# Ten tables looked up in place of eight in a DLRM tower: 64 gathers, four banks, a row buffer for each tile

**Profiler page.** How to read it: one execution, slowest core, us unless ns; L and a number is a source line. 1 busy time by engine, 2 the same in 40 slices (tenths; PEclk the granted TensorE clock), 3 DMA queues, 4 the chain that set the end, 5 groups by cost and what they waited for, 6 DMA issues and landing times.

```text
span 127.7 us, 3365 instructions
## 1 busy us (share of the span) xinstructions
PE 95.5 (75%) x1474; PEld 79.6 (62%) x1474; DVE 52.4 (41%) x104; ACT 50.9 (40%) x83; POOL 81.8 (64%) x79
## 2 busy tenths in 40 slices
PE   6959291799979998693199699348586994677992
PEld 3536280677847886482199597357466984567891
DVE  1389938407999692233401044401030152014211
ACT  4375894548829931036311063122016112403120
POOL 2288977978888897878777878777778787000000
PEclk9999999769999999999657999995555599689999
DMA  1999987382097995212121212121212121000000
GB/s 52 258 277 283 248 237 217 80 246 62 21 266 217 224 282 167 67 46 62 41 59 49 65 48 62 41 51 51 64 49 60 42 67 41 21 5 5 0 0 0
DMA packets 6686, 13.20 MB, mean 103 GB/s; under 512 B 1863, under 2 KB 2889, under 8 KB 6672
## 3 DMA queue, kind: packets, MB, share of 16 engines
q1 hardware_dynamic: 4224, 8.01, 23.2%
q0 software_dynamic: 2304, 4.72, 13.8%
q10 hardware_dynamic: 144, 0.26, 0.8%
HBM read 12.98 MB, written 0.00 MB: 102 GB/s over the span
## 4 chain that ended last, share of the span: by engine, by line
POOL 53%; PE 18%; issue 18%; DMA 8%; POOLq 1%; DVE 1%
POOL rows L270 53%; PE h_full_ps L402 6%; PE gram_ps L356 5%; DMA rows<-in_tbl,ids_sb 4%; DMA ids_sb<-in_ids_gathered 4%; PE h_ps L323 2%; PE last_bank_ps L323 1%; PE last_bank_ps L311 1%; POOLq L74 1%; PE h_ps L333 1%; PE pairs_ps L311 1%; PE h_full_ps L343 1%; DVE h_t L569 0%; PE pairs_ps L382 0%; DVE y L575 0%
## 5 line engine op out<-in xcount | busy, mean ns | idle before, releaser
L270 POOL DMA_INDIRECT rows<-in_tbl,ids_sb x72 | 81.1, 1126 | 25.8 <-issue 21.3
L549 DVE TENSOR_SCALAR one_hot<-lookup_ids,row_number 125x512 fp32r<-125x512 int32 x52 | 21.6, 487 | 7.5 <-PE h_full_ps L294 3.8
L356 PE MATMUL gram_ps<-feats 128*32 128x27 f32 x1024 | 14.8, 209 | 6.3 <-issue 5.1
L290 PE MATMUL h_full_ps<-one_hot,table_high 125*128 125x512 f32 x64 | 18.5, 413 | 0.0
L356 PEld LDWEIGHTS gram_ps<-feats 128*32 128x32 f32 x1024 | 12.8, 125 | 8.8 <-issue 7.8
L294 PE MATMUL h_full_ps<-one_hot,table_low 125*128 125x512 f32 x64 | 18.1, 407 | 0.0
L198 ACT COPY feats<-pairs_ps 128x512 f32<-128x512 f32 x8 | 8.4, 1047 | 23.5 <-PE pairs_ps L311 23.5
L402 PE MATMUL h_full_ps<-pairs_t,w_pairs_sb 117*128 117x128 f32 x96 | 15.3, 321 | 0.0
L294 PEld LDWEIGHTS h_full_ps<-one_hot,table_low 125*128 125x128 f32 x64 | 12.9, 201 | 3.0
L402 PEld LDWEIGHTS h_full_ps<-pairs_t,w_pairs_sb 117*128 117x128 f32 x96 | 14.5, 236 | 0.2 <-issue 0.2
L290 PEld LDWEIGHTS h_full_ps<-one_hot,table_high 125*128 125x128 f32 x64 | 11.9, 193 | 2.3
(11 more groups left out here) (44 smaller groups left out, 87.9 us busy)
## 6 DMA issues: line engine op xcount, KB each, us to landing
table<-in_tbl SPq DMA_DIRECT2D x8, 448.0 KB
lookup_ids<-in_ids_looked_up SPq DMA_DIRECT2D x7, 256.0 KB, 4.5
rows<-in_tbl,ids_sb POOLq DMA_INDIRECT x72, 2.7
w_pairs_sb<-in_w_pairs SPq DMA_DIRECT2D x1, 702.0 KB
w_sb<-in_W_top SPq DMA_DIRECT2D x1, 512.0 KB
w_dense_sb<-in_w_dense SPq DMA_DIRECT2D x1, 512.0 KB
table<-in_tbl SPq DMA_DIRECT2D x8, 52.0 KB
lookup_ids<-in_ids_looked_up ACTq DMA_DIRECT2D x1, 256.0 KB, 4.4
```

The costliest lines, as they stand in the source:

```text
L270: nc.gpsimd.indirect_dma_start(out=rows[place][:, slot, :], out_offset=None, in_=gathered_tables[slot], in_offset=bass.IndirectOffsetOnAxi ...
L290: nc.tensor.matmul(lookup_ps[j % 2], table_high[j % SPLIT_BUFFERS][:, c * DIM:(c + 1) * DIM], one_hot[j % 2][c][:, :], start=(c == 0), sto ...
L356: last = nc.tensor.matmul(gram_ps[SLOTS * s:SLOTS * (s + 1), i, 0:FEATS], feats[:, i, s, :], feats[:, i, s, 0:FEATS], start=True, stop=Tru ...
L549: nc.vector.tensor_scalar(one_hot[j % 2][c][:, :], lookup_ids[0:LOOKUP_PARTS, j, :], row_number[0:LOOKUP_PARTS, c:c + 1], None, ALU.is_equ ...
```

**Timings so far.**

| what | before |
|---|---|
| time, median of 3 runs | 129.16 us (128.73 to 130.38) |
| time of the profiled execution | 129.51 us |
| span of the profiled execution | 127.7 us |
| PE busy (matmul) | 95.5 us (75%) |
| GpSimd busy | 81.8 us (64%) |
| VectorE busy | 52.4 us (41%) |
| ScalarE busy | 50.9 us (40%) |
| mean granted TensorE clock | 0.88 |
| moved by DMA | 13.20 MB |

**Computes.**

```python
e = jnp.stack([tbl_0[ids[:, 0]], tbl_1[ids[:, 1]], ..., tbl_25[ids[:, 25]]], axis=1)
sd = jnp.einsum('bfd,bd->bf', e, r_dense_features)
ss = jnp.einsum('bfd,bgd->bfg', e, e)
pairs = ss[:, iu, ju]                     # iu, ju = triu_indices(26, k=1)
h = jnp.concatenate([r_dense_features, sd, pairs, r_dense_features], axis=1)
h = jnp.maximum(h @ W_top1 + b_top1, 0.0)
h = jnp.maximum(h @ W_top2 + b_top2, 0.0)
y = h @ W_top3
```

**Patch.** Two of the tables of 1,250 rows are looked up as well, in ten chunks of 125 rows each, so ten look-ups of 84 chunks stand in place of eight of 64. VectorE makes 69 one-hot matrices in place of 52 and ScalarE 15 in place of 12. 16 tables are left to gather: 64 gathers, four full banks for each tile. Each tile has its own row buffer, and no gather waits for a transpose. The first tile's banks are transposed behind look-ups 1, 2, 4 and 6. The PSUM bank of the fifth row bank now holds half of the second layer's sums.

```diff
-LOOKUPS = 8
-LOOKED_UP = [f for f in range(FIELDS) if TABLE_ROWS[f] == min(TABLE_ROWS)][:LOOKUPS]
+LOOKUPS = 10
+LOOKED_UP = sorted(range(FIELDS), key=lambda f: TABLE_ROWS[f])[:LOOKUPS]
...
-LOOKUP_CHUNKS = 8
-LOOKUP_PARTS = min(TABLE_ROWS) // LOOKUP_CHUNKS
-
-DVE_CHUNKS = [7 if j % 2 else 6 for j in range(LOOKUPS)]
-ACT_CHUNKS = [LOOKUP_CHUNKS - chunks for chunks in DVE_CHUNKS]
+LOOKUP_PARTS = 125
+CHUNKS_OF = [TABLE_ROWS[f] // LOOKUP_PARTS for f in LOOKED_UP]
+LOOKUP_CHUNKS = max(CHUNKS_OF)
...
+DVE_CHUNKS = [chunks - (1 if j % 2 else 2) for j, chunks in enumerate(CHUNKS_OF)]
+ACT_CHUNKS = [CHUNKS_OF[j] - chunks for j, chunks in enumerate(DVE_CHUNKS)]
...
+BANKS_AFTER = {1: 0, 2: 1, 4: 2, 6: 3}
...
-        rows = [sb(f"rows{place}", [128, GATHERS, DIM]) for place in range(PLACES)]
+        rows = [sb(f"rows{t}", [128, GATHERS, DIM]) for t in range(TILES)]
...
-        last_bank_ps = pb("last_bank_ps", [128, PER_BANK, TILE])
-        h2_ps = pb("h2_ps", [128, 512])
+        h2_ps = pb("h2_ps", [128, 2, 512])
...
-        second_ps = [h2_ps[:, 0:TILE], last_bank_ps[:, PER_BANK - 1, :]]
-        score_ps = h2_ps[0:1, TILE:2 * TILE]
+        second_ps = [h2_ps[:, c, 0:TILE] for c in range(J2)]
+        score_ps = h2_ps[0:1, 0, TILE:2 * TILE]
...
             for t in range(TILES):
-                place = min(t, PLACES - 1)
                 for bank in range(ROW_BANKS):
-
-                    if t >= PLACES:
-                        pool.wait_ge(bank_transposed, (t - 1) * ROW_BANKS + bank + 1)
-                        pool.nop(nofuse=True)
                     for slot in slots_of(bank):
                         ids_column = t * GATHERS + slot
                         nc.gpsimd.indirect_dma_start(
-                            out=rows[place][:, slot, :], out_offset=None, in_=gathered_tables[slot],
+                            out=rows[t][:, slot, :], out_offset=None, in_=gathered_tables[slot],
                             in_offset=bass.IndirectOffsetOnAxis(ap=ids_sb[:, ids_column:ids_column + 1], axis=0),
-                        ).then_inc(gathered[place][bank], 16)
+                        ).then_inc(gathered[t][bank], 16)
...
             for j in range(LOOKUPS):
                 look_up(j)
-                if j < ROW_BANKS:
-                    transpose_bank(0, 0, j)
-            for bank in range(LOOKUPS, ROW_BANKS):
-                transpose_bank(0, 0, bank)
+                if j in BANKS_AFTER:
+                    transpose_bank(0, BANKS_AFTER[j])
```

More of the change, by code:

```diff
@@ L9 @@
               1000, 1000, 1250, 1000, 1000, 12500, 1000, 12500, 12500, 1250, 12500, 1250, 1250]
-LOOKUPS = 8
-LOOKED_UP = [f for f in range(FIELDS) if TABLE_ROWS[f] == min(TABLE_ROWS)][:LOOKUPS]
+LOOKUPS = 10
+LOOKED_UP = sorted(range(FIELDS), key=lambda f: TABLE_ROWS[f])[:LOOKUPS]
 GATHERED = [f for f in range(FIELDS) if f not in LOOKED_UP]
 GATHERS = len(GATHERED)
-LOOKUP_CHUNKS = 8
-LOOKUP_PARTS = min(TABLE_ROWS) // LOOKUP_CHUNKS
-DVE_CHUNKS = [7 if j % 2 else 6 for j in range(LOOKUPS)]
-ACT_CHUNKS = [LOOKUP_CHUNKS - chunks for chunks in DVE_CHUNKS]
+LOOKUP_PARTS = 125
+CHUNKS_OF = [TABLE_ROWS[f] // LOOKUP_PARTS for f in LOOKED_UP]
+LOOKUP_CHUNKS = max(CHUNKS_OF)
+CHUNK_COUNTS = sorted(set(CHUNKS_OF))
+CHUNKS_IN_ALL = sum(CHUNK_COUNTS)
+FIRST_ROW_NUMBER = [sum(CHUNK_COUNTS[:CHUNK_COUNTS.index(chunks)]) for chunks in CHUNKS_OF]
+DVE_CHUNKS = [chunks - (1 if j % 2 else 2) for j, chunks in enumerate(CHUNKS_OF)]
+ACT_CHUNKS = [CHUNKS_OF[j] - chunks for j, chunks in enumerate(DVE_CHUNKS)]
 DVE_CHUNKS_BEFORE = [sum(DVE_CHUNKS[:j]) for j in range(LOOKUPS)]
@@ L39 @@
 LATE_BANKS = 3
-PLACES = 3
+assert GATHERS == ROW_BANKS * PER_BANK
 TABLE_BUFFERS = 2
@@ L84, in dlrm_tower @@
         ids_sb = sb("ids_sb", [128, TILES * GATHERS], i32)
-        rows = [sb(f"rows{place}", [128, GATHERS, DIM]) for place in range(PLACES)]
+        rows = [sb(f"rows{t}", [128, GATHERS, DIM]) for t in range(TILES)]
         dense_rows = sb("dense_rows", [128, TILES, DIM])
         lookup_ids = sb("lookup_ids", [128, LOOKUPS, BATCH], i32)
-        row_number_i = sb("row_number_i", [128, LOOKUP_CHUNKS], i32)
-        row_number = sb("row_number", [128, LOOKUP_CHUNKS])
-        minus_row_number = sb("minus_row_number", [128, LOOKUP_CHUNKS])
+        row_number_i = sb("row_number_i", [128, CHUNKS_IN_ALL], i32)
+        row_number = sb("row_number", [128, CHUNKS_IN_ALL])
+        minus_row_number = sb("minus_row_number", [128, CHUNKS_IN_ALL])
         distance = [sb(f"distance{i}", [LOOKUP_PARTS, BATCH]) for i in range(max(ACT_CHUNKS))]
@@ L126, in dlrm_tower @@
         early_pairs_ps = [pairs_ps[:, c, :].rearrange("p (n b) -> p n b", n=PER_BANK) for c in range(2)]
-        bank_ps = [early_pairs_ps[0], early_pairs_ps[1], early_gram_ps[0], early_gram_ps[1], last_bank_ps[:, :, :]]
+        bank_ps = [early_pairs_ps[0], early_pairs_ps[1], early_gram_ps[0], early_gram_ps[1]]
         assert ROW_BANKS <= len(bank_ps)
@@ L158, in dlrm_tower @@
         dense_copied = sem("dense_copied")
-        gathered = [[sem(f"gathered{place}_{bank}") for bank in range(ROW_BANKS)] for place in range(PLACES)]
+        gathered = [[sem(f"gathered{t}_{bank}") for bank in range(ROW_BANKS)] for t in range(TILES)]
         bank_transposed = sem("bank_transposed")
@@ L205, in pair_view, with row_number_column @@
             return bass.AP(base.tensor, base.offset, [list(base.ap[0]), [SLOTS, DIAGS], [SLOTS + 1, count]])
+        def row_number_column(numbers, j, c):
+            column = FIRST_ROW_NUMBER[j] + c
+            return numbers[0:LOOKUP_PARTS, column:column + 1]
         def load_lookup_ids(engine, j):
@@ L218, in load_table @@
             def load_table(j):
-                rows_first = 112 * LOOKUP_CHUNKS
-                sp.dma_start(table[j % TABLE_BUFFERS][0:112, :],
-                             lookup_tables[j][0:rows_first, :].rearrange("(p c) d -> p (c d)", c=LOOKUP_CHUNKS)
+                chunks = CHUNKS_OF[j]
+                rows_first = 112 * chunks
+                sp.dma_start(table[j % TABLE_BUFFERS][0:112, 0:chunks * DIM],
+                             lookup_tables[j][0:rows_first, :].rearrange("(p c) d -> p (c d)", c=chunks)
                              ).then_inc(table_loaded[j % TABLE_BUFFERS], 16)
-                sp.dma_start(table[j % TABLE_BUFFERS][112:LOOKUP_PARTS, :],
-                             lookup_tables[j][rows_first:, :].rearrange("(p c) d -> p (c d)", c=LOOKUP_CHUNKS)
+                sp.dma_start(table[j % TABLE_BUFFERS][112:LOOKUP_PARTS, 0:chunks * DIM],
+                             lookup_tables[j][rows_first:, :].rearrange("(p c) d -> p (c d)", c=chunks)
                              ).then_inc(table_loaded[j % TABLE_BUFFERS], 16)
@@ L249, in _ @@
         def _(pool):
-            nc.gpsimd.iota(row_number_i[:, :], pattern=[[1, LOOKUP_CHUNKS]], base=0,
-                           channel_multiplier=LOOKUP_CHUNKS).then_inc(row_number_i_set, 1)
+            for n, chunks in enumerate(CHUNK_COUNTS):
+                first = sum(CHUNK_COUNTS[:n])
+                nc.gpsimd.iota(row_number_i[:, first:first + chunks], pattern=[[1, chunks]], base=0,
+                               channel_multiplier=chunks).then_inc(row_number_i_set, 1)
             nc.gpsimd.memset(ones[:, :], 1.0).then_inc(ones_set, 1)
@@ L281, in look_up @@
                     pe.wait_ge(lookup_copied, j - 1)
-                for chunks in (range(DVE_CHUNKS[j]), range(DVE_CHUNKS[j], LOOKUP_CHUNKS)):
+                for chunks in (range(DVE_CHUNKS[j]), range(DVE_CHUNKS[j], CHUNKS_OF[j])):
                     pe.wait_ge(table_high_split, j + 1)
@@ L295, in look_up, with transpose_bank @@
                                                 table_low[j % SPLIT_BUFFERS][:, c * DIM:(c + 1) * DIM],
-                                                one_hot[j % 2][c][:, :], start=False, stop=(c == LOOKUP_CHUNKS - 1))
+                                                one_hot[j % 2][c][:, :], start=False, stop=(c == CHUNKS_OF[j] - 1))
                 last.then_inc(looked_up, 1)
-            def transpose_bank(t, place, bank):
-                if place == 0 and bank == 2:
+            def transpose_bank(t, bank):
+                if t == 0 and bank == 2:
                     pe.wait_ge(dense_copied, 1)
-                if bank in (2, 3) and place > 0:
+                if bank in (2, 3) and t > 0:
                     pe.wait_ge(gram_turned, t * 2)
-                tiles_here = t - (PLACES - 2) if place == PLACES - 1 else 1
-                pe.wait_ge(gathered[place][bank], tiles_here * (16 * len(slots_of(bank))))
+                pe.wait_ge(gathered[t][bank], 16 * len(slots_of(bank)))
                 for slot in slots_of(bank):
-                    last = nc.tensor.transpose(bank_ps[bank][:, slot % PER_BANK, :], rows[place][:, slot, :],
+                    last = nc.tensor.transpose(bank_ps[bank][:, slot % PER_BANK, :], rows[t][:, slot, :],
                                                ident[:, :])
```

(33 more changed lines are left out.)

**Effect.** Run time went down by 3.7%.

| what | before | after |
|---|---|---|
| time, median of 4 runs each | 129.49 us (128.73 to 130.38) | 125.13 us (123.94 to 126.96) |
| span of the profiled execution | 127.7 us | 122.9 us |
| PE busy | 95.5 us (75%) | 100.7 us (82%) |
| GpSimd busy | 81.8 us | 78.7 us |
| VectorE busy | 52.4 us | 63.1 us |

The change makes the kernel faster: the ratio of after to before is 0.963, with a 95% interval of 0.952 to 0.974. (It leaves disturbed runs out, so it is not exactly the quotient of the medians; a fourth run of before was added to the three above.)

A forecast was written before the change was run, and what follows sets the result against it. GpSimd's queue of gathers was taken to bound the kernel; -10.5 - 0.3 + 4.0 + 0.9 = -5.9 us, from 129.16 to about 123.2 us, with a range of 119.5 to 127.0.

The forecast's parts named there:

- Eight gathers are worth 10.5 us of issue: GpSimd's queue: with eight gathers gone, the 64th, issued at 97.00 us, is last, so the last issue moves forward 10.5 us.
- The wait for a row buffer, 0.3 us, goes: GpSimd's gathers: the wait for a row buffer disappears, taking 0.3 us off the time.
- The added VectorE work costs the gathers 4.0 us: Beside the look-ups: 17 more one-hots and two larger low splits, 11.3 us of VectorE, cost gathers an estimated further 4.0 us.
- 0.35 us for each us that VectorE is busy: First 50 us: gathers lost some 11.6 us while VectorE was busy for 33, about 0.35 us per busy us.
- 0.9 us more behind the last gather, for a full last bank: After the last gather: four transposes and a 1.05 us copy replace two (0.69 us) and 0.59, adding 0.9 us.
- The look-ups end near 55, and TensorE is ready near 100, ahead of the last gather: TensorE: look-ups end near 55 us, not 50; third tile ready near 100, before the last gather at about 103.
- TensorE would become the limit at 129.5: Strongest opposing case: at half clock a tile takes nearer 19 us, three tiles end at 112, time about 129.5 us.

**Why the prediction was right.**

**The main cause.** GpSimd's queue of gathers set the end before and sets it after, and it has eight gathers less. With those eight left out and nothing added the kernel took 121.15 us against 129.39 beside it, 8.2 less, and the last gather was issued at 97.64 us in place of 107.48. The whole change gained 4.4, since the two added look-ups keep VectorE busy, and VectorE's instructions hold GpSimd's gathers. The changed kernel was also run with only that VectorE work cut down: 16 of the 17 added one-hots written in 16 of 512 columns, and the two added low splits in 256 of 1,280. Then the last gather landed at 101.06 us in place of 104.98 (0.7 of it by an earlier first gather) and the time was 121.70 us against 130.94 beside it.

**The sum.** From the trace of before to that of after:

```
127.7  span before
-10.5  the 64th gather is the last (97.00 in place of 107.48)
 +0.7  first gather at 6.40 in place of 5.71
 +3.9  wider spacing of the 64 gathers: 3.0 up to the 27th, 0.9 behind it
 +0.8  last gather, issue to landing 3.38 in place of 2.58
 +0.3  from its landing to the last tile's products 1.88 in place of 1.59
=122.9 (122.9 measured)
```

**Point by point.**

- *Eight gathers are worth 10.5 us of issue*: right. The kernel with the eight left out and nothing added moved the last issue by 9.8.
- *The wait for a row buffer, 0.3 us, goes*: a misreading. Every gather stands about 0.3 us behind the one before, and this one stood no further off than the others (the row below, of before). The term should have been nothing. The row buffers and the later transposes alone took 128.37 us against 129.39, with executions that overlap.

```profile
75.18 0.94 POOL L270 DMA_INDIRECT rows<-in_tbl,ids_sb  x1 [0.30 <-PE pairs_ps L311]
```

- *The added VectorE work costs the gathers 4.0 us*: the total of 3.9 is near, in part by luck. Beside the look-ups, where the 4.0 was worked out, the gathers lost 3.0 more. The work was priced too high: the prediction multiplied 17 one-hots by their mean of 0.487 us, but their records overlap (52 of them are 21.6 us busy), and they added 7.0 us, not 8.3. The rate, 0.35 us for each us that VectorE is busy, doesn't hold in general either. Writing 39 one-hots in 16 columns took 10.0 us from VectorE and 6.8 from the gathers; shortening five low splits took 5.2 and 6.1. What counts is which instruction a gather meets, and when: beside one-hots it takes 1.25 us in place of 0.94, or is held until their row ends (1.68, 2.07 and 2.47 us), and one caught in a low split is done only 0.8 to 0.9 us after the split. Gathers lost most where VectorE's instructions followed one another without a gap. What decides which one-hots a gather slips between stays open.
- *VectorE's copy of the looked-up features* was in no step, and it is most of what the gathers lost beyond that. It runs once for each tile, and with ten features in place of eight the three later ones grew from 1.27 to 1.49 us. The gathers that met them lost 0.4, 0.6 and 0.5 us before, and 0.9, 0.8 and 0.8 after. The last of these is the last gather itself: it started at 101.60 us, 0.2 after the copy (101.42 to 102.91), and took GpSimd 1.79 us. Which gather meets the copy is chance, but one did each time: with VectorE's work cut down it was the 62nd or 63rd, which took 1.8 to 2.1 us and put off those behind it. With less of the tables loaded it was the last gather again, at 1.71.
- *0.9 us more behind the last gather, for a full last bank*: mis-sized, 0.3 measured. The bank's copy of 1.03 us has taken the place of matmuls of 0.85 us that ran before the products anyway, beside the short copy.
- *The look-ups end near 55, and TensorE is ready near 100, ahead of the last gather*: right in direction, with a thinner margin. The last look-up's matmul ended at 52.9 us, since look-ups follow one another without waits for early banks; those were 2.6, 3.6 and 1.2 us, and the first was not in the prediction. But TensorE was ready for the last bank only at 104.0 us, and waited 1.1 us where some 3 were forecast. In the 50 us before, it waited 3.6 us for other banks, and the mean granted clock was 0.61 from 58 to 63 us and 0.50, the lower level of 1.2 GHz, from 94 to 100. That TensorE would become the limit at 129.5 did not come about, and with the same matmuls and less VectorE work the kernel ran in 116.49 and 119.11 us, in traces with a granted clock of 0.94 in place of 0.89.
- *The first gather 0.7 us later* was in no step. It started when the ids had landed. In five traces of kernels with ten look-ups that was between 5.67 and 6.40 us, in three with eight 5.71 each time, so the 0.7 is mostly scatter of one execution.

The predicted 123.2 us was 1.9 below the measured 125.1. In the terms 1.1 of it is found: 0.8 us on the last gather, 0.7 on the first and 0.2 in the spacing were missing, and 0.6 behind the last bank was counted too much. The rest is scatter: the traced executions differ by 4.8 us and the medians by 4.4, and the median of before was 0.3 higher in the second measurement.

**The mechanism beside the pages.** The Trainium skill (SBUF — State Buffer, section "SBUF: two separate sides") says that VectorE and GpSimd share a pair of ports to SBUF as an exclusive lock, and that a DMA which GpSimd issues waits for its descriptors while VectorE runs an operation that takes both ports. The traces agree that it blocks rather than slows: a gather caught in VectorE's copy of the looked-up features from 66.01 to 67.52 us took 1.88 us and ended at 68.00, while its neighbours took 0.94. The same page ("A bandwidth-pool intuition that's wrong (but worth ruling out)") gives "DVE-end + ~115 ns" for the end of the block; here a gather's instruction ended 0.5 us after such a copy and 0.8 to 0.9 after a split. On two-input operations such as the low split it says ("Who interferes with whom") that they take only the read side of the pair and contend with GpSimd's reads of SBUF, and it infers that they did not stall a DMA because writing its descriptors needs the write side. These gathers take their ids from SBUF, and they are held: with five low splits cut to 16 columns they were 6.1 us shorter in all. Which of the ports a gather waits for no run here shows.

**What to carry to other kernels.**

When work is moved from a queue that bounds the kernel to other engines, ask whether the new work also slows that queue: here 10 us of VectorE's look-up work, with a longer copy for each tile, took back about 4 of 10.5 us gained from GpSimd. Price such interference by the instruction that does it (the excess of each gather over its undisturbed 0.94 us, laid beside the other engine's time line) rather than by busy time, since 5 us of low splits cost about as much as 10 us of one-hots. Take a mean from the busy time divided by the count where records overlap. And read the bounding queue by the landing of its last element, not only by its issue: whether a hold meets the last gather or the one before, it goes into the end, but only the second shows in the last issue.

**What the runs showed of the hardware that was not expected.**

- A low split of 1.21 us on VectorE keeps a gather from ending until 0.8 to 0.9 us after its end, so that a gather of 0.94 us takes up to 2.3, and 2.92 where a split and a copy follow one another (48.60 to 51.35 us). A gather begun before a split is sometimes not held: in the changed kernel one from 34.75 to 35.93 us ended within a split that began at 35.43, and with 39 one-hots cut to 16 columns one from 19.89 to 20.83 us took its 0.94 beside a split from 19.97.
- One-hots of 0.41 us each, back to back, let most gathers through at 1.25 us but held three of the changed kernel until their row ended, for up to 2.47 us.
- Copies on VectorE that read PSUM were not seen to hold a gather: with five low splits cut, a gather took 0.94 us from 29.30 beside such a copy of 1.09 us from 29.16. In the changed kernel one of 1.04 us from 80.67 to 81.71 lay beside a gather that ended at 81.30, 0.5 us after the SBUF copy ahead of it, and the next took 0.94.
- Taking waits away from the look-ups made the gathers slower: with 72 gathers, a row buffer for each tile and later transposes three gathers took 3.60, 3.21 and 3.21 us, the longest of all traces, in place of at most 2.78 before. The first of them began at 16.48 us, in a stretch (10 to 20 us) in which VectorE was busy for 10.0 of 10 us; before, it was busy for 7.4 there.
